# Gate and up products of batches 1 to 3 as seven block products of the Winograd form in place of eight, with weight sums kept in DRAM

### What is the reference?

```python
def _L0_ffn_ref(x, W1, W2, W3):            # x: (4, 512, 512), W1, W3: (2048, 512), W2: (512, 2048)
    up_gate = jnp.einsum('bsd,hd->bsh', x, W1)
    up_lin = jnp.einsum('bsd,hd->bsh', x, W3)
    hidden = jax.nn.silu(up_gate) * up_lin
    hidden = fwht(hidden)
    return jnp.einsum('bsh,dh->bsd', hidden, W2)

x = hidden_states                           # (4, 512, 512), f32
x = x + _layernorm(_L0_attn_ref(_layernorm(x), ...))    # three 512x512 projections, gated scan, output projection
x = x + _layernorm(_L0_ffn_ref(_layernorm(x), W1, W2, W3))
```

### Which lines change?

Batch 0 computes its gate and up products as before. For batches 1 to 3 a pair of hidden chunks (2x128), the 512 rows of a batch (2x256) and the contraction (2x256) form a 2x2 block product for gate and for up, done as seven block products of 6 matmuls with 256 columns each, per pair and weight, in place of eight. The steps GP (p1), GQ (p2, p6), GR (p7, p5) and GU (p4, p3) hold them in a bank each; ScalarE copies p1 out (GP), and VectorE adds the parts (GQ, GR, GU) into one f32 tile in SBUF for gate and one for up, from which the activation steps now read.

The four sums of input blocks are made by GpSimd (ZA) ahead of the transposes, so a batch has seven ZT steps in place of four, each of four 128x128 transposes. The four sums of weight blocks are made once, during batch 0: the raw weights are loaded a second time (SL), added by GpSimd (SA, four additions for each of 8 pairs), split by ScalarE (SH) and VectorE (SO), and stored to DRAM (AS, SS); each of batches 1 to 3 streams 8 blocks of 128 x 14,336 bytes back through three slots (WL). The down product reads hidden tiles two chunks at a time. All five order tables are new, those of batch 0 included.

```diff
+Z_EXP = 9
+SLOTS = 3
...
 PE_ORDER = """
...
-D.3.22 D.3.23 GA.3.8:6 D.3.24 UP.3.8:4 D.3.25 D.3.26 D.3.27 GA.3.9:7 D.3.28 UP.3.9:5 D.3.29 D.3.30 D.3.31
...
+ZT.3.0:5 D.2.49 ZT.3.1:6 D.2.50 ZT.3.2:4 D.2.51 ZT.3.3:7 D.2.52 ZT.3.4:5 D.2.53 D.2.54 ZT.3.5:6 D.2.55 ZT.3.6:4
+D.2.56 D.2.57 D.2.58 D.2.59 GP.3.0:7 GQ.3.0:5 GR.3.0:6 GP.3.1:4 GQ.3.1:7 GU.3.0:5 GR.3.1:4 GP.3.2:6 GU.3.1:7
+GQ.3.2:5 GR.3.2:6 GP.3.3:4 GQ.3.3:7 GU.3.2:5 GR.3.3:4 D.2.60 GU.3.3:6 GP.3.4:7 D.2.61 GQ.3.4:5 D.2.62 D.2.63
...
+D.3.8 D.3.9 D.3.10 D.3.11 D.3.12 D.3.13 D.3.14 D.3.15 D.3.16 D.3.17 GU.3.8:6 D.3.18 GR.3.9:5 D.3.19 D.3.20
...
+        comb_raw = kb(32, 8).bitcast(F32).rearrange("p (c w k n) -> p c w k n", c=2, w=2, k=KC)
+
+        def comb_sum(j):
+            return kb(40 + 8 * (j % 2), 8).rearrange("p (w s c m) -> p w s c m", w=2, s=2, c=2)
+
+        def quad(c, h):
+
+            return comb_raw[:, c, :, 2 * h:2 * h + 2, :].rearrange("p w k n -> p w (k n)")
+
+        def slot_of(b, j):
+            return (HC // 2 * (b - 1) + j) % SLOTS
+
+        def comb_w(b, j, w, block, part):
+
+            at = kb(56 + 14 * slot_of(b, j), 14)
+            if block < 2:
+                return at[:, 0:2048].rearrange("p (w s k n) -> p w s k n", w=2, s=2, k=KC)[:, w, part, 2 * block:2 * block + 2]
+            if block == 2:
+                return at[:, 2048:3072].rearrange("p (w s k n) -> p w s k n", w=2, s=2, k=2)[:, w, part]
+            spot = (3, 0, 2, 1)[block - 3]
+            return at[:, 3072:7168].rearrange("p (w s q k n) -> p w s q k n", w=2, s=2, q=4, k=2)[:, w, part, spot]
+
+        def comb_z(b, q, part):
+
+            if q < 4:
+                flat, at = xb[:, b % 2].rearrange("p s k t -> p (s k t)"), 1024 * q + 512 * part
+            else:
+                flat, at = ring, (98 if b % 2 else 40) * KB + 1024 * (q - 4) + 512 * part
+            return flat[:, at:at + 512].rearrange("p (k t) -> p k t", k=2)
+
+        def z_count(b, q):
+
+            return q + 1 if b == 0 else TC + 7 * (b - 1) + q + 1
+
...
+        p_copy = junk[:].bitcast(F32).rearrange("p (w t) -> p w t", w=2)
+
+        def combined(w):
+
+            return kb(46 + 4 * w, 4).bitcast(F32)
+
+        def comb_rows(q):
+
+            return res[:, q - 3].rearrange("p (i d) -> p i d", i=2)
 
...
+            if b > 0 and c % 4 >= 2:
+                return kb(32 + 2 * (c % 4 - 2) + part, 1)
+            return hsp[:, c % 2, part]
+
+        def hid_tile(b, c, t, part):
+
+            if b == 0:
+                return hid(b, c, part)[:, chunk(t)]
+            at = c % 2 * 2 + t // 2
+            return hid(b, c - c % 2 + (0, 1, 1, 0)[at], part)[:, chunk((0, 2, 0, 2)[at] + t % 2)]
 
...
+            def store_chunks(j, _):
+                sp.wait_ge(wt_lo, 4 * j + 4)
+                if j >= 2:
+                    sp.wait_ge(st_a[j % 2], 32 * (j // 2))
+                sp.dma_start(w_comb[j, :, 0:2048], ffn_w(2 * j).rearrange("p w s k n -> p (w s k n)")).then_inc(st_a[j % 2], 16)
+                sp.dma_start(w_comb[j, :, 2048:3072].rearrange("p (q m) -> p q m", q=4),
+                             ffn_w(2 * j + 1)[:, :, :, 2:4, :].rearrange("p w s k n -> p (w s) (k n)")).then_inc(st_a[j % 2], 16)
+
+            def load_raw_pair(j, _):
+                if j == 0:
+                    sp.wait_ge(up_mm, 2)
+                    sp.wait_ge(st_a[0], 32)
+                else:
+                    sp.wait_ge(s_lo, 2 * j)
+                sp.dma_start(comb_raw.rearrange("p c w k n -> p c (w k n)"),
+                             w_13t[2 * j:2 * j + 2].rearrange("c p w k n -> p c (w k n)")).then_inc(ld_s, 16)
+
+            def store_sums(j, _):
+                sp.wait_ge(s_lo, 2 * j + 2)
+                sp.dma_start(w_comb[j, :, 3072:7168], kb(40 + 8 * (j % 2), 8)).then_inc(st_s[j % 2], 16)
+
+            def load_combined(b, j):
+                n = HC // 2 * (b - 1) + j
+                if b == 1:
+                    sp.wait_ge(st_a[j % 2], 32 * (j // 2 + 1))
+                    sp.wait_ge(st_s[j % 2], 16 * (j // 2 + 1))
+                if n < SLOTS:
+                    for i in range(2):
+                        sp.wait_ge(st_a[i], 32 * (HC // 4))
+                    sp.wait_ge(up_mm, (10, 13, 16)[n])
+                else:
+                    sp.wait_ge(up_mm, HC + 2 * (n - SLOTS) + 2)
+                sp.dma_start(kb(56 + 14 * slot_of(b, j), 14), w_comb[j]).then_inc(ld_wc[n % SLOTS], 16)
 
...
             def zt(b, t):
                 wait_bank("ZT", b, t)
-                pe.wait_ge(z_norm, TC * b + t + 1)
-                transpose_tile(bank("ZT", b, t), rows[:, t]).then_inc(z_mm, 1)
+                if b == 0:
+                    pe.wait_ge(z_norm, t + 1)
+                    transpose_tile(bank("ZT", b, t), rows[:, t]).then_inc(z_mm, 1)
+                    return
+                dst = bank("ZT", b, t)
+                if t < 3:
+                    pe.wait_ge(z_norm, TC * b + (4 if t == 2 else 2))
+                    tiles, half = (0, 0, 2)[t], (0, 1, 1)[t]
+                    src = rows[:, tiles:tiles + 2, 256 * half:256 * half + 256]
+                else:
+                    pe.wait_ge(z_cmb, TC * (b - 1) + t - 2)
+                    src = comb_rows(t)
+                for k in range(2):
+                    for i in range(2):
+                        last = pe.transpose(dst[:, 256 * k + P * i:256 * k + P * (i + 1)], src[:, i, chunk(k)], ident[:])
+                last.then_inc(z_mm, 1)
 
...
+            def product(dst, b, j, w, block, q, start, stop):
+                for k in range(2):
+                    a_hi, a_lo = comb_w(b, j, w, block, 0)[:, k, :], comb_w(b, j, w, block, 1)[:, k, :]
+                    b_hi, b_lo = comb_z(b, q, 0)[:, k, :], comb_z(b, q, 1)[:, k, :]
+                    last = three_passes(dst, a_hi, a_lo, b_hi, b_lo, start and k == 0, stop and k == 1)
+                return last
+
+            def two_products(kind, b, g, one, two, done, by=1):
+                j, w = divmod(g, 2)
+                n = HC // 2 * (b - 1) + j
+                wait_bank(kind, b, g)
+                dst = bank(kind, b, g)
+                if one:
+                    product(dst[:, 0:256], b, j, w, *one, True, False)
+                product(dst[:, 256:512], b, j, w, *two, not one, True).then_inc(done, by)
+
+            def products_p1(b, g):
+                j, w = divmod(g, 2)
+                n = HC // 2 * (b - 1) + j
+                if g == 0:
+                    pe.wait_ge(z_hi, z_count(b, 6))
+                    pe.wait_ge(z_lo, z_count(b, 6))
+                if w == 0:
+                    pe.wait_ge(ld_wc[n % SLOTS], 16 * (n // SLOTS + 1))
+                two_products("GP", b, g, None, (0, 0), gp_mm)
+
+            def products_p2_p6(b, g):
+                two_products("GQ", b, g, (1, 1), (4, 4), gq_mm)
+
+            def products_p7_p5(b, g):
+                two_products("GR", b, g, (5, 5), (3, 3), gr_mm)
+
+            def products_p4_p3(b, g):
+                wait = up_mm if g % 2 else ga_mm
+                two_products("GU", b, g, (2, 6), (6, 2), wait, 2)
+
             def down(b, at):
                 c, t = divmod(at, TC)
                 n = HC * b + c
                 if t == 0:
-                    pe.wait_ge(hid_hi, n + 1)
-                    pe.wait_ge(hid_lo, n + 1)
+                    ready = n + 1 if b == 0 or c % 2 else n + 2
+                    pe.wait_ge(hid_hi, ready)
+                    pe.wait_ge(hid_lo, ready)
                     if n == 0:
                         pe.wait_ge(h2_lo, 2 * UNITS)
...
+            def sums_hi(j, _):
+                act.wait_ge(sa_rdy, 4 * j + 4)
+                if j < 2:
+                    act.wait_ge(up_mm, 4 + 2 * j)
+                    act.wait_ge(st_a[(j + 1) % 2], 32 * ((j + 1) // 2 + 1))
+                else:
+                    act.wait_ge(st_s[j % 2], 16 * (j // 2))
+                for w in range(2):
+                    act.activation(comb_sum(j)[:, w, 0], comb_raw[:, :, w].rearrange("p c k n -> p c (k n)"), ACT.Copy,
+                                   scale=w_s[:, w:w + 1]).then_inc(s_hi, 1)
+
+            def copy_product(b, g):
+
+                n = HC * (b - 1) + g
+                act.wait_ge(gp_mm, n + 1)
+                if n > 1:
+                    act.wait_ge(gq_rdy, n - 1)
+                act.activation(p_copy[:, g % 2], bank("GP", b, g)[:, 256:512], ACT.Copy).then_inc(sp_rdy, 1)
+
...
             def ga(b, c):
                 n = HC * b + c
-                act.wait_ge(ga_mm, n + 1)
+                if b == 0:
+                    act.wait_ge(ga_mm, n + 1)
+                    src = bank("GA", b, c)[:]
+                else:
+                    act.wait_ge(gu_rdy if c % 2 else gr_rdy, n - HC + 1 - c % 2)
+                    src = combined(0)[:, c % 2 * 512:c % 2 * 512 + 512]
...
+                elif b == 1 and c in (2, 3):
+                    act.wait_ge(s_lo, HC)
                 elif n >= EARLY + 2 and not late(b, c):
```

(170 more changed lines are left out.)

206 lines of the change are left out of this document (91 added, 115 removed).

### What did one profiled run look like?

How to read it: one execution, slowest core, us unless ns; L and a number is a source line. 1 busy time by engine, 2 the same in 40 slices (tenths; PEclk the granted TensorE clock), 3 DMA queues, 4 the chain that set the end, 5 groups by cost and what they waited for, 6 DMA issues and landing times.

```text
span 757.1 us, 8872 instructions
## 1 busy us (share of the span) xinstructions
PE 724.5 (96%) x3380; PEld 340.3 (45%) x3380; DVE 367.4 (49%) x660; ACT 247.0 (33%) x409; POOL 238.9 (32%) x224
## 2 busy tenths in 40 slices
PE   4995979999999999999999999999999999999996
PEld 2443434444444454444444454444444454444443
DVE  6995898932333585323334564333333534211223
ACT  5577654722223232222321222222321223111121
POOL 3953899301121352111222422111222412111122
PEclk9996999999999999999999999999999999999999
DMA  9942220000000030400000111400000100200002
GB/s 335 418 165 89 99 69 1 28 1 1 1 0 1 10 103 29 140 1 0 1 1 14 43 56 31 137 1 1 0 1 15 42 0 29 84 0 1 1 0 84
DMA packets 16026, 38.45 MB, mean 51 GB/s; under 512 B 1904, under 2 KB 2160, under 8 KB 15472
## 3 DMA queue, kind: packets, MB, share of 16 engines
q1 hardware_dynamic: 15984, 37.89, 14.2%
HBM read 29.49 MB, written 8.39 MB: 50 GB/s over the span
## 4 chain that ended last, share of the span: by engine, by line
PE 87%; DVE 5%; POOL 2%; issue 2%; ACT 2%; DMA 1%; DVEq 0%; SPq 0%; POOLq 0%; ACTq 0%
PE ps L448 27%; PE ps L450 27%; PE ps L449 27%; DVE ring L860 2%; PE ps L600 2%; PE ps L492 2%; PE ps L601 1%; DVE si L909 1%; DVE o_s L914 1%; POOL rstd L1068 1%; POOL res L1095 1%; DMA rows<-L_attn_hidden_states 1%; PE ps L549 1%; POOL w2t L1115 1%; ACT ot L666 0%
## 5 line engine op out<-in xcount | busy, mean ns | idle before, releaser
L448 PE MATMUL ps<-xb,ring 128*128 128x512 f16 x704 | 266.8, 379 | 2.9 <-DVE ring L860 2.9
L450 PE MATMUL ps<-xb,ring 128*128 128x512 f16 x704 | 266.8, 379 | 0.0
L449 PE MATMUL ps<-xb,ring 128*128 128x512 f16 x704 | 266.8, 379 | 0.0
L1119 POOL TENSOR_TENSOR hsp<-sga,hsp 128x512 f16<-128x512 f32 x56 | 65.4, 1168 | 274.1 <-ACT hsp L779 274.1
L1030 DVE SCALAR_TENSOR_TENSOR sga<-ps,gate_c,sga 128x512 f32<-128x512 f32 x64 | 47.9, 749 | 177.4 <-ACT sga L767 177.3
L448 PEld LDWEIGHTS ps<-xb,ring 128*128 128x128 f16 x704 | 68.9, 98 | 86.7 <-issue 5.9
L450 PEld LDWEIGHTS ps<-xb,ring 128*128 128x128 f16 x704 | 68.9, 98 | 83.1
L449 PEld LDWEIGHTS ps<-xb,ring 128*128 128x128 f16 x704 | 68.9, 98 | 82.9 <-issue 2.0
L779 ACT ACTIVATE hsp<-sga 128x512 f16<-128x512 f32 x56 | 35.3, 630 | 164.5 <-PE ps L450 158.8
L450 PE MATMUL ps<-w2t,hsp 128*128 128x512 f16 x224 | 84.9, 379 | 0.0
L448 PE MATMUL ps<-w2t,hsp 128*128 128x512 f16 x224 | 84.9, 379 | 0.0
(11 more groups left out here) (152 smaller groups left out, 766.3 us busy)
## 6 DMA issues: line engine op xcount, KB each, us to landing
ring<-W13t SPq DMA_DIRECT2D x16, 512.0 KB, 11.0
rows<-L_attn_hidden_states SPq DMA_DIRECT2D x16, 256.0 KB, 3.3
w2t<-W2t SPq DMA_DIRECT2D x8, 512.0 KB, 12.7
res<-L_attn_hidden_states SPq DMA_DIRECT2D x16, 256.0 KB, 3.5
x_rows<-res SPq DMA_DIRECT2D x16, 256.0 KB, 2.0
x1r<-x_rows SPq DMA_DIRECT2D x16, 256.0 KB, 3.0
out<-res SPq DMA_DIRECT2D x16, 256.0 KB, 3.3
ring<-L_attn_Wf SPq DMA_DIRECT2D x1, 1024.0 KB, 6.5
```

What stands on the lines that cost most here:

```text
L448: pe.matmul(dst, a_hi, b_hi, start=start, stop=False)
L449: pe.matmul(dst, a_hi, b_lo, start=False, stop=False)
L450: return pe.matmul(dst, a_lo, b_hi, start=False, stop=stop)
L1119: pool.tensor_tensor(hid(b, c, 1), sga[:, c % 2], hid(b, c, 0), ALU.subtract).then_inc(hid_lo, 1)
```

### How fast was the old version?

| | before |
|---|---|
| time, median of 3 runs | 756.98 us (756.78 to 760.01) |
| the profiled execution's own time | 758.88 us |
| its span in the profile | 757.1 us |
| TensorE matmul busy | 724.5 us (96%), x3380 |
| TensorE weight load busy | 340.3 us (45%) |
| VectorE busy | 367.4 us (49%) |
| ScalarE busy | 247.0 us (33%) |
| GpSimd busy | 238.9 us (32%) |
| chain that ended last | PE 87%, DVE 5%, POOL 2%, issue 2%, ACT 2%, DMA 1% |
| HBM read and written | 29.49 MB and 8.39 MB, 50 GB/s over the span |

### What happened to the run time?

Run time went down by 3.1%.

The kernel after the change takes 735.08 us (median of 4 runs, 734.16 to 735.6) against 757.0 us before (756.78 to 760.01, 4 runs): 22 us faster. The ratio on record, which is not simply the quotient of these two medians (0.971), is 0.9694, with a 95% interval of 0.9675 to 0.9713. The profiled execution took 735.6 us, with a span of 733.8 us against 757.1. The profiled execution before took 758.88 us, 1.9 us more than the median, so the two profiles lie 23.3 us apart.

The account below looks back on a forecast made before the run. TensorE was taken to bound the kernel where the change acts. Products save 24 to 32 us and transposes give back 4, a net of 20 to 28; against it 3 to 9 us of waits. Forecast 737 us, range 728 to 753 us.

Parts of the forecast that it names:

- TensorE bounds the stretch: From 375 to 550 us TensorE is busy for all 175 us at full clock, so other engines' work there costs nothing.
- A matmul of 256 columns at 0.108 to 0.112 us: New gate and up products: 2016 such matmuls, weight loads hidden, take 218 to 226 us, replacing some 250 us.
- Three more steps a batch: Added ZT steps on TensorE, four transposes in 0.44 us each step, give back 9 x 0.44 = 4 us.
- The net of 20 to 28 us before waits: TensorE's products save 24 to 32 us, less 4 us for added transposes: 20 to 28 us saved.
- 3 to 9 us of waits: Where products run without D between, TensorE idles 3 to 9 us, with one combined tile and four banks.
- nearly as long per step: In product steps without D between, VectorE needs 4.1 us per step against TensorE's 4.5 us.
- The strongest other side: Combining passes hold the banks; TensorE waits about 0.8 us for each of 48 half-pairs, 38 us, ending at some 770 us.
- Additions of weight blocks on GpSimd during batch 0: The 32 additions in batch 0, 1.17 us each, are 37 us and should mostly fit beside TensorE's work.

### Why was the prediction right?

**Main cause.** In the gate and up products, batches 1 to 3 do 2016 matmuls of 256 columns in place of 1152 of 512 columns, on TensorE, which had no idle time there. Their steps took 221.8 us in place of 248.6 us, which is 26.8 us less; more transposes of the normalised input gave back 4.3 us; the rest of the order changed by -1.1 us in sum. That makes the 23.6 us by which the last down product ends earlier in the profiled executions, which took 758.9 and 735.6 us; the medians went from 757.0 to 735.1 us. With the eighth block product computed again and nothing else altered the kernel took 766.1 us, 31.0 us more, where 288 matmuls at 0.109 us are 31.4 us.

**TensorE bounds the stretch, so its matmuls count in full: right.** It was busy for all 175 us from 375 to 550 us before and after, and its matmuls started at their full pace there. Adding 31 us of matmuls added 31 us.

**A matmul of 256 columns at 0.108 to 0.112 us with its weight load hidden: right, 0.109.** It was worked out from a row with half the columns (56 ns apart at 128 columns) and one with twice as many (216 ns), and the median distance of starts in the trace after is 109 ns. Weight loads rose to 58% of the span, 98 ns each, and the pace of the matmuls beside them stayed at 109 ns. The Trainium skill, in "TensorE: Matmul & The Clock Gate", section "Back-to-back issue gap", gives N / 2.4 + 2.5 ns, which is 109 ns at N = 256, as the gap of an isolated matmul on a warm engine. For a stream of weight loads and matmuls the same section gives about 81 ns at N = 128 and 131 ns at N = 512. The matmuls here come in such streams, and they start 56, 109 and 216 ns apart at 128, 256 and 512 columns, so the measurement agrees with the formula and not with the two figures for streams.

**Three more steps a batch that transpose the normalised input of the FFN, four transposes each, 4 us: right, 4.3 us.**

**The net of 20 to 28 us before waits: right, 25 us.** At the measured paces it is 1152 x 0.216 - 2016 x 0.109 = 29.1 us for the products, less 9 x 0.44 = 4 us for the transposes. The sum held nothing for the rest of the new order, whose -1.1 us came as a small piece of luck.

**3 to 9 us of waits because VectorE's combining runs close to TensorE: the term that was mis-sized.** The product steps of batches 1 to 3 took 221.8 us where 2016 x 0.109 is 219.7, so waits cost them at most 2.1 us; the largest, 1.1 us, was for a combining pass. Two things were off. The passes were cheaper than put: 0.69 us each of 512 columns, not 0.75, and 2.49 us for a half-pair (gate or up for one pair of chunks), not 2.65. More than that, the reasoning took "nearly as long per step" to mean idle time: 4.1 against 4.5 us is still less than TensorE's own time, and the trace shows VectorE waiting for TensorE before more than half of the 512-column combining passes, not the reverse. One more combining pass of 0.69 us per half-pair, 32 us of VectorE work in all, moved the kernel only to 736.0 us. With some 2 us of waits in place of the 3 to 9, the kernel came out 2 us below the 737 us that were forecast. The expectation that TensorE would stand idle for several us was wrong, and the forecast range was wide enough to hold both.

**The strongest other side, combining passes that hold the banks and make TensorE wait 0.8 us per half-pair, which ends at 770 us: wrong for this kernel, but a real limit.** With three more passes for each half-pair the kernel took 760.3 us, 1.0017 of the kernel before (0.9999 to 1.0035): 17.2 us of TensorE's waits for the pass that frees a bank appeared, in 18 pieces, and the whole gain was gone.

**Additions of weight blocks on GpSimd during batch 0, 37 us, fit beside TensorE: right, though they took 43 us, 1.35 us each and not 1.17.** With next to nothing left of them the kernel took 735.0 us, with 41 us less on GpSimd. The prediction named no cost for the stream of 1,792 KB blocks from DRAM, and it has none: without 21 of the 24 loads the kernel took 734.8 us. The splits of the weight sums on ScalarE and VectorE, their stores and the second load of the raw weights were not taken out one by one; the gate and up products of batch 0, which they run beside, took 84.6 us in place of 82.9, of which 1.0 us is a wait for the transform of W2.

What was not tried: the new order tables with the old eight products of 512 columns, since their steps do not exist in both. The split by step bounds what they can be worth: the old products of batches 1 to 3 already ran without waits (1152 x 0.216 is 248.8 us, and they took 248.6), and outside the products and the transposes all differences sum to -1.1 us.

### What carries over to other kernels?

When the trace shows TensorE full over a stretch at full clock, price a change of its work by the distance of matmul starts at the nearest shapes; here that sum came true within some 3 us. For an algebraic saving that moves work to another engine, compare that engine's time per step with TensorE's in the stretch with the least other work: at 80% busy in such a stretch it cost next to nothing here, and at 97%, with three passes more, waits for its release of banks ate the whole gain. A chain of waits that moves to another engine is no proof of a loss: look at the busy time of the bound engine in its window, and at the distance of its starts.
